# Expert tiles of a mixture layer: gate and up from exact float32 products to three split f32r products

**Profiler page.** How to read it: one execution, slowest core, us unless ns; L and a number is a source line. 1 busy time by engine, 2 the same in 40 slices (tenths; PEclk the granted TensorE clock), 3 DMA queues, 4 the chain that set the end, 5 groups by cost and what they waited for, 6 DMA issues and landing times.

```text
span 2147.4 us, 39428 instructions
## 1 busy us (share of the span) xinstructions
PE 1996.0 (93%) x14894; PEld 1338.8 (62%) x14895; DVE 1258.1 (59%) x2577; ACT 1027.4 (48%) x1932; POOL 151.6 (7%) x219
## 2 busy tenths in 40 slices
PE   3679999999999999999999998989899999999898
PEld 2366665786665876666876664867744444444676
DVE  7757778766778766777766777663322222222466
ACT  3326877536777536777536778311122222222121
POOL 0000000000000000000000000035400000000553
PEclk9879999999999999999999999989989999999999
DMA  5133111234111243111252120379732222222686
GB/s 175 61 133 106 54 60 60 73 128 124 42 60 60 74 152 120 44 38 60 89 169 87 41 90 21 113 269 390 276 98 88 90 94 89 88 89 87 214 264 208
DMA packets 149613, 245.82 MB, mean 114 GB/s; under 512 B 19392, under 2 KB 69184, under 8 KB 147408
## 3 DMA queue, kind: packets, MB, share of 16 engines
q1 hardware_dynamic: 127472, 196.41, 27.8%
q0 software_dynamic: 10240, 33.56, 4.6%
q10 hardware_dynamic: 11744, 13.67, 1.8%
HBM read 155.45 MB, written 88.15 MB: 113 GB/s over the span
## 4 chain that ended last, share of the span: by engine, by line
PE 68%; DVE 14%; ACT 8%; issue 6%; DMA 3%; POOL 0%; SPq 0%; ACTq 0%; DVEq 0%; POOLq 0%
PE psS L2032 11%; PE psV L882 8%; PE psQ L917 6%; PE psS L1017 6%; PE psT L2056 6%; PE psS L852 5%; PE psS L1975 5%; PE psV L894 4%; ACT rs L597 2%; DVE E L1249 2%; ACT E L575 2%; PE psV L1017 2%; PE psV L2020 2%; DMA xres<-x_rows 1%; PE psT L936 1%
## 5 line engine op out<-in xcount | busy, mean ns | idle before, releaser
L1249 DVE TENSOR_TENSOR E<-E,EB 128x1024 f32<-128x1024 f32 (+3 forms) x384 | 358.2, 954 | 135.4 <-ACT E L575 134.2
L575 ACT ACTIVATE E<-psS,negc 128x1024 f32<-128x1024 f32 (+1 forms) x320 | 326.8, 1023 | 104.6 <-PE psS L852 101.0
L882 PE MATMUL psV<-E,V 128*32 128x512 f32 (+3 forms) x3072 | 287.9, 492 | 1.9 <-DVE E L1249 1.8
L852 PE MATMUL psS<-QT,KT 64*128 64x512 f32 (+3 forms) x2304 | 259.1, 360 | 5.3 <-ACT E L575 5.3
L2032 PE MATMUL psS<-wgu,xeT 128*128 x576 | 259.1, 593 | 0.0
L852 PEld LDWEIGHTS psS<-QT,KT 64*128 64x128 f32 x2304 | 186.3, 187 | 56.0 <-issue 20.5
L597 ACT ACTIVATE rs<-den 32x256 f32<-32x256 f32 x512 | 211.4, 413 | 6.2
L917 PE MATMUL psQ<-Wst,xnTh 128*128 128x256 f32 x896 | 178.2, 297 | 10.6 <-DVE qn L1285 8.2
L2190 DVE TENSOR_TENSOR lh<-psS,lh 128x256 f32<-128x256 f32 x72 | 30.5, 424 | 242.8 <-ACT lh L1927 242.8
L2032 PEld LDWEIGHTS psS<-wgu,xeT 128*128 128x128 f32 x576 | 103.9, 190 | 103.4 <-issue 103.3
L917 PEld LDWEIGHTS psQ<-Wst,xnTh 128*128 128x128 f32 x896 | 140.0, 193 | 34.9 <-issue 19.1
(11 more groups left out here) (320 smaller groups left out, 3419.0 us busy)
## 6 DMA issues: line engine op xcount, KB each, us to landing
EB<-bias_rows SPq DMA_DIRECT2D x32, 1024.0 KB, 6.2
sorted_rows<-zero SPq DMA_DIRECT2D x4, 4608.0 KB, 22.7
xe<-sorted_rows SPq DMA_DIRECT2D x72, 256.0 KB, 2.7
expert_rows<-yo SPq DMA_DIRECT2D x72, 256.0 KB, 2.0
Wst<-wq_parts SPq DMA_DIRECT2D x16, 1024.0 KB, 8.3
xtok<-in_x SPq DMA_DIRECT2D x8, 1024.0 KB, 10.0
xt<-in_x SPq DMA_DIRECT2D x32, 256.0 KB, 3.0
x_rows<-y SPq DMA_DIRECT2D x32, 256.0 KB, 2.0
```

The lines of the kernel that those rows point to most:

```text
L575: act.activation(E[:, F % 4, :, 0:w], psS[F % 2][:, :, 0:w], ACT.Exp, bias=sb["negc"][:]).then_inc(e["exp_made"], 1)
L852: ins = pe.matmul(psS[F % 2][:, h, at:at + w], KT[rows, ks, j * P:(j + 1) * P], QT[rows, n % 2, qs, q:q + w], start=(s == 0), stop=(s == 2))
L882: pe.matmul(psV[rows, 0, q - 512 * c:q - 512 * c + w], V3[:, j, QD * x:QD * (x + 1)], E[:, F % 4, h, at:at + w], start=False, stop=(f + 1 ...
L1249: ins = dve.tensor_tensor(E[:, F % 4, :, at:at + w], E[:, F % 4, :, at:at + w], EB[n % 2][:, :, q - P * j:q - P * j + w], ALU.mult)
```

**Timings so far.**

- time, median of 3 runs: 2148.05 us (2142.42 to 2148.41)
- the profiled execution's own time / its span: 2149.15 us / 2147.4 us
- mean granted TensorE clock: 0.974 of full speed
- PE busy: 1996.0 us (93%)
- PE weight load busy: 1338.8 us (62%)
- DVE busy: 1258.1 us (59%)
- ACT busy: 1027.4 us (48%)
- expert loop (first `T` to last `gu`): about 1559 to 1986 us
- gate and up products of the experts, busy: 259.1 us

**Task.**

```python
x = x + attention_layer(x, ...)
logits = (x @ wt.T + repeat(g @ wg.T)) / 2
topk_w, topk_idx = top_k(softmax(logits), 2)      # 8 experts
topk_w = topk_w / (topk_w.sum(-1) + 1e-20)
gp = leaky(einsum('th,ehm->etm', x, w_gate))      # h = 512, m = 256
up = einsum('th,ehm->etm', x, w_up)
y_all = einsum('etm,emh->eth', gp * up, w_down)
y = (y_all[topk_idx, row] * topk_w).sum(1)
p = leaky(x @ sw_gate) * (x @ sw_up) @ sw_down    # shared expert, m = 512
x = x + y + p
```

**Patch.** The gate and up products of an expert tile become twelve f32r products instead of four float32 ones. The picked weights (128 partitions x 2048 elements) are split per tile, in two halves of two k blocks: ScalarE copies a half rounded (`wh0`, `wh1`) and VectorE subtracts the copy from the whole (`wl0`, `wl1`), each half in a buffer of its own (`wc0`, `wc1`); the transposed rows are split in the same way (`xTc`, `xl`). The expert number is read into a register on ScalarE, VectorE and TensorE, ahead of the wait that follows. A round's order is now the order in which the steps are listed, and every product lies one round later; in TensorE's round the row transposes follow the down product. The gate and up weights of six experts are loaded earlier by SyncE. The first products of the shared expert's second half no longer stand between the last rounds, and the conversion of their rows waits for the last expert product. Beside it a few steps of the attention's schedule and of its start are placed elsewhere, and two of each four residual sums of the last part are made ahead of the gathered rows' sums.

```diff
...
-    place("xe", [P, 2, D], offset=kt)
-    place("xeT", [P, 2, KD, P], offset=kt + 4096)
-    place("heT", [P, 2, MD // P, P], offset=kt + 8192)
+    place("wc0", [P, 2, 2, 512], F32R, offset=kt)
+    place("xe", [P, 2, D], offset=kt + 8192)
+    place("xeTh", [P, 2, KD, P], F32R, offset=kt + 12288)
+    place("wc1", [P, 2, 2, 512], F32R, offset=q)
+    place("xeTl0", [P, KD, P], F32R, offset=gt)
+    place("xeTl1", [P, KD, P], F32R)
+    place("heT", [P, 2, MD // P, P], offset=wk + 4096)
...
-        for lag in range(deep, -1, -1):
-            t = i - lag
-            if isinstance(t, int) and not 0 <= t < count:
-                continue
-            for n in steps:
-                if lags[n] == lag:
-                    steps[n](t, (t if isinstance(t, int) else r - lag) % unroll)
+        for n in steps:
+            t = i - lags[n]
+            if not isinstance(t, int) or 0 <= t < count:
+                steps[n](t, (t if isinstance(t, int) else r - lags[n]) % unroll)
...
-MOE_CREDITS = dict(xT_made=2, xT_copied=2, g_used=2, hT_made=2, h_copied=1, dn_made=2, yo_made=4, noted=1)
-LAG = dict(load=0, T=0, xTc=0, gu=1, tl=1, lh=1, T2=2, hTc=2, dn=3, yc=3, store=4)
-LEAD = 4
+MOE_CREDITS = dict(xT_made=2, xT_copied=2, x_split=2, gu_half=1, g_used=2, hT_made=2, h_copied=1, dn_made=2, yo_made=4, noted=1)
+LAG = dict(load=0, T=0, xTc=0, xl=0, wh0=1, wh1=1, wl0=1, wl1=1, gu=2, tl=2, lh=2, T2=3, hTc=3, dn=4, yc=4, store=5)
+LEAD = 6
...
-            act.wait_ge(m["ysh_made"], HALF)
+            act.wait_ge(m["gu_made"], SLOTS)
...
+        def gate_up_weights(x, up):
+            w, n = ("w_up", MD) if up else ("w_gate", 0)
+            sp.dma_start(sb["wgu"][:, x, :, n:n + MD], a[w][x].rearrange("(k p) n -> p k n", p=P)).then_inc(m["w_exp"], 16)
...
+        for x in range(NE - 2):
+            for up in range(2):
+                gate_up_weights(x, up)
...
-                if i == HALF - 2:
+                if i == HALF - 4:
                     for u in range(2):
                         first_load(u)
+                residual(i + 2)
...
-            act.wait_ge(c["g_used"], i + 1)
+            if not isinstance(i, int) or i >= 2:
+                act.wait_ge(m["gu_made"], value(act, i - 1))
...
+        def split_first(i, r):
+            if isinstance(i, int) and i == 0:
+                act.wait_ge(m["w_exp"], 48 * NE)
+                act.wait_ge(m["gs_made"], 2 * NG)
+            picked.append(act.value_load(slei[0:1, bass.ds(i, 1)], min_val=0, max_val=NE - 1))
+            act.wait_ge(c["gu_half"], i + 1)
+            act.activation(wch[0][:, 0].rearrange("p k n -> p (k n)"),
+                           wgu[:, bass.ds(picked[0], 1), 0:2, :].rearrange("p a k n -> p (a k n)"), ACT.Copy).then_inc(m["w_hi"], 1)
+
+        def split_second(i, r):
+            if isinstance(i, int) and i == 0:
+                act.wait_ge(m["ysh_made"], HALF)
+            if not isinstance(i, int) or i >= 1:
+                act.wait_ge(m["gu_made"], value(act, i))
+            act.activation(wch[1][:, 0].rearrange("p k n -> p (k n)"),
+                           wgu[:, bass.ds(picked.pop(), 1), 2:4, :].rearrange("p a k n -> p (a k n)"), ACT.Copy).then_inc(m["w_hi"], 1)
...
-        pipelined(act, dict(xTc=xTc, tl=tls, yc=yc), SLOTS, 2, LAG, head=next_half)
+        pipelined(act, dict(yc=yc, wh0=split_first, tl=tls, wh1=split_second, xTc=xTc), SLOTS, 2, LAG, tail=next_half)
...
-                pe.wait_ge(m["w_exp"], 48 * NE)
                 pe.wait_ge(m["h_made"], HALF - 1 + i)
-            pe.wait_ge(c["xT_copied"], i + 3)
+            pe.wait_ge(c["x_split"], i + 3)
             pe.wait_ge(c["g_used"], i + 1)
-            x = picked.pop() if picked else expert(i)
-            for k in range(KD):
-                ins = pe.matmul(G[u], xeT[:, u, k, :], wgu[:, bass.ds(x, 1), k, :].rearrange("p a n -> p (a n)"),
-                                start=(k == 0), stop=(k == KD - 1))
-            ins.then_inc(m["gu_made"], 1)
+            for half in range(2):
+                pe.wait_ge(m["w_lo"], value(pe, i * 2 + KD + 2 + half + 1))
+                for k in range(2):
+                    kk = 2 * half + k
+                    for s, (x_, w_) in enumerate(PROD):
+                        ins = pe.matmul(G[u], (xeTh[:, u], xeTl[u][:])[x_][:, kk, :], wch[half][:, w_, k, :],
+                                        start=(kk + s == 0), stop=(kk == KD - 1 and s == 2))
+                ins.then_inc(m["gu_made"] if half else c["gu_half"], 1)
...
+            x = expert(i)
             pe.wait_ge(c["h_copied"], i + 2)
             pe.wait_ge(c["yo_made"], i + 4)
-            x = expert(i)
-            if not isinstance(i, int) or i + 2 < SLOTS:
-                picked.append(expert(i + 2))
...
-        pipelined(pe, dict(T=T, gu=gu, T2=T2, dn=dn), SLOTS, 2, LAG, head=last_down, tail=next_half)
+        pipelined(pe, dict(dn=dn, T=T, T2=T2, gu=gu), SLOTS, 2, LAG, head=last_down)
         for g in range(NG // 2, NG):
-            for q in range(3 if g == NG // 2 else 0, 4):
+            for q in range(4):
...
+        def x_part(i, r):
+            u = r % 2
+            dve.wait_ge(c["xT_copied"], i + 3)
+            dve.tensor_tensor(xeTl[u][:].rearrange("p k t -> p (k t)"), A[u], xeTh[:, u].rearrange("p k t -> p (k t)").bitcast(F32),
+                              ALU.subtract).then_inc(c["x_split"], 1)
+
+        picked = []
+
+        def part(i, half, x):
+            dve.wait_ge(m["w_hi"], value(dve, i * 2 + KD + 2 + half + 1))
+            dve.tensor_tensor(wch[half][:, 1].rearrange("p k n -> p (k n)"),
+                              wgu[:, bass.ds(x, 1), 2 * half:2 * half + 2, :].rearrange("p a k n -> p (a k n)"),
+                              wch[half][:, 0].rearrange("p k n -> p (k n)").bitcast(F32), ALU.subtract).then_inc(m["w_lo"], 1)
+
+        def part_first(i, r):
+            picked.append(dve.value_load(slei[0:1, bass.ds(i, 1)], min_val=0, max_val=NE - 1))
+            part(i, 0, picked[0])
+
+        def part_second(i, r):
+            part(i, 1, picked.pop())
...
+        pipelined(dve, dict(hTc=hTc, wl0=part_first, lh=lhs, wl1=part_second, xl=x_part), SLOTS, 2, LAG, head=last_sums, tail=next_half)
...
+            k = 4 * (g - NG // 2)
+            for u in range(2):
+                add(HALF + k + u)
             for u in range(4):
-                last(4 * (g - NG // 2) + u)
+                if u >= 2:
+                    add(HALF + k + u)
+                last(k + u)
...
```

More of the change, by code:

```diff
@@ L106, in arena @@
     place("eT", [P, S], F32R)
-    place("gout", [P, D])
+    gt = place("gout", [P, D])
     r = place("rs0", [P, S])
@@ L204 @@
          (2, "mid"): (("den", 0),), (2, "end"): (("hi_o", 1), ("rx1", -2)), (3, "mid"): (("r0", 0),), (3, "end"): (("rx0", -1),),
-         (4, "mid"): (("rx1", -1),), (5, "mid"): (("rx0", 0),), (5, "end"): (("den", 1),), (6, "pre"): (("rx1", 0),),
+         (4, "mid"): (("rx1", -1),), (5, "mid"): (("rx0", 0),), (5, "end"): (("den", 1), ("rx1", 0)),
          (6, "mid"): (("r0", 1),), (7, "mid"): (("den", 2), ("rx0", 1)), (7, "end"): (("r0", 2),), (8, "mid"): (("rx1", 1),)}
@@ L214 @@
 DVE_TAIL = {(0, "pre"): (("nrm", 7),), (0, "end"): (("lgc", 6), ("lgc", 7))}
-DVE_D = {(0, "end"): (("ev", -1),), (1, "end"): (("lo_o", 0), ("rr", -1)), (2, "pre"): (("ev", 0),),
+DVE_D = {(0, "end"): (("ev", -1),), (1, "pre"): (("norm", -3),), (1, "end"): (("lo_o", 0), ("rr", -1)), (2, "pre"): (("ev", 0),),
          (2, "end"): (("lo_o", 1),), (3, "mid"): (("norm", -2),), (3, "end"): (("rr", 0),), (5, "pre"): (("norm", -1),), (5, "end"): (("ev", 1),),
-         (6, "end"): (("rr", 1),), (7, "pre"): (("ev", 2),), (7, "mid"): (("norm", 0),), (8, "pre"): (("rr", 2),), (9, "pre"): (("norm", 1),)}
-DVE_L = {(9, "mid"): (("norm", 2),)}
+         (6, "end"): (("rr", 1),), (7, "pre"): (("ev", 2),), (7, "mid"): (("norm", 0),), (8, "pre"): (("rr", 2),)}
+DVE_L = {(9, "pre"): (("norm", 1),), (9, "mid"): (("norm", 2),)}
 DVE_Q = {(2, "end"): (("red", 0),), (3, "pre"): (("qn", 0),), (4, "end"): (("red", 1),), (5, "pre"): (("qn", 1),),
@@ L302, in attention @@
     pM = psQ[:, 0:NTT]
-    s_rows, s_gain, s_b1, s_g1, s_cond, s_gn, s_W, s_mask, s_wg = (
-        sem("s_" + n) for n in ("rows", "gain", "b1", "g1", "cond", "gn", "W", "mask", "wg"))
+    s_rows, s_gain, s_b1g1, s_cond, s_gn, s_W, s_mask, s_wg = (
+        sem("s_" + n) for n in ("rows", "gain", "b1g1", "cond", "gn", "W", "mask", "wg"))
     s_w1, s_w2, s_late, s_wo = sem("s_w1"), sem("s_w2"), sem("s_late"), sem("s_wo")
@@ L407, in _ @@
             sp.dma_start(gn[:], a["g_norm"].rearrange("(k p) -> p k", p=P), allow_slow_non_contiguous=True).then_inc(s_gn, 16)
-            sp.dma_start(rows["b1"][:], bcast(a["b1"], D)).then_inc(s_b1, 16)
-            sp.dma_start(rows["g1"][:], bcast(a["g1"], D)).then_inc(s_g1, 16)
+            sp.dma_start(rows["b1"][:], bcast(a["b1"], D)).then_inc(s_b1g1, 16)
+            sp.dma_start(rows["g1"][:], bcast(a["g1"], D)).then_inc(s_b1g1, 16)
```

(78 more changed lines are left out.)

**Effect.** New time over old: 0.9762, so faster.

The changed kernel takes 2096.59 us (2093.87 to 2097.72, 4 runs) against 2148.23 us of the kernel before in the same comparison (2142.42 to 2150.09, 4 runs): a ratio of 0.9762, 95% interval 0.9746 to 0.9779, or 51.6 us less. The forecast was 2101 us.

What follows compares the result with a forecast made beforehand. The prediction took TensorE to bound the loop over 72 expert tiles, busy 100 of 100 us. Its sum was 2148 - 52 + 4 + 6 - 5 = 2101 us, between 2086 and 2128.

Steps and rivals of the forecast that it cites:

- it would wait at no weight half: Expert loop: copy and subtraction of a weight half, 2.28 us, fit into 3.73 us of TensorE's other work.
- VectorE's added 2.4 us a tile: Expert loop: two subtractions of 1.22 us per tile, with VectorE's total of 4.37 us staying under 5.09.
- TensorE alone would still set the period: Expert loop: TensorE still sets the tile's period, then about 5.09 us, with 0.05 us a tile allowed.
- The saving on TensorE: Gate and up product: twelve f32r products take 2.72 us instead of 3.44, saving 0.72 us a tile, 52 us over 72.
- the slack of VectorE: Expert loop: slack about 0.7 us less register load and waits; allowance 0.05 us a tile, 4 us more.
- strongest way to slower: Expert loop: copy and subtraction not overlapped, 2.28 us exposed a tile, about 2260 us; chance of slower 0.05.
- Filling and draining: Ends of the expert loop: deeper pipeline, next half's conversion behind the last product, 6 us more.
- The earlier moves: Outside the expert loop: earlier residual sums and moves in the attention give back about 5 us.

Runs made afterwards that it cites:

- small splits: Changed kernel with each tile's copies and subtractions cut to 256 columns (first tile whole), without expert-number register loads on ScalarE and VectorE: 2084.97 us.

**Why the prediction was right, and where its terms were off.**

**The main cause** is the form of the product, in a loop that TensorE bounds. With only the gate and up products put back to float32, and their expert number still read ahead, the kernel took 2137.2 us against 2096.6 us: 40.6 of the 51.6 us. Four float32 products of 512 columns took 3.44 us, twelve f32r products 2.85 us; the period of a tile went from 5.81 to 5.24 us, and 71 periods give 40 us. That TensorE bounded the loop before, that it would wait at no weight half, and that VectorE's added 2.4 us a tile would mostly hide, held. That TensorE alone would still set the period did not.

**The saving on TensorE was sized nearly right.** Forecast were 0.72 us a tile, from f32r products of the shared expert. TensorE's own sum is 5.11 us when nothing holds it back (measured with small splits: 2085.0 us), so 0.70 us, or 50 us in all. The block of twelve takes 2.82 to 2.85 us and not 2.72, as the first two products behind the short transposes take 0.55 us; the step from the hidden transposes to the product is shorter by 0.08 us in return. The Trainium skill ("FP8 and Floating Point Precision", section "TensorE Precision Notes") counts four passes through the array for a true float32 product; this case's trace is near that with 0.86 us for a float32 product against 0.227 us for an f32r one, a factor of 3.8.

**The term that was mis-sized is the slack of VectorE.** The prediction counted VectorE's busy time, 4.37 us of 5.09, and allowed 0.05 us a tile, 4 us. It was the wrong sum to count. The prediction also checked a wait, copy and subtraction in 2.28 us against 3.73 us of other work on TensorE, but ended it at the subtraction and left out what VectorE has to do next. What matters is one chain through three engines: the first half product ends, ScalarE copies the next weights (1.06 us), VectorE subtracts (1.22 us), only then makes the hidden rows' products (two of 0.42 us), and only then can TensorE transpose the hidden rows and begin the next product. That chain took 5.24 us, 0.13 us over TensorE's sum, so it set the period. With copies and subtractions at full size, but without expert numbers read on ScalarE and VectorE, the period was 5.12 us and the time 2086.9 us (9.5 of the 9.7 us came off between the first and the last down product); with one subtraction made twice, 1.3 us more in that chain, the period was 6.49 us and the time 2187.8 us (a single execution), at a VectorE that was busy for 81 of 100 us. The chain cost 9.7 us where 4 were allowed. The prediction's strongest way to slower, that the splits are exposed as VectorE's order delays them, named this place: 0.13 us a tile were exposed and not 2.28 us. The margin was thin, for with 1.3 us more on VectorE the kernel is slower than before.

**Filling and draining** was forecast at 6 us more and came out as less. To the first down product the kernel is 3.8 us shorter, and from the last one to the end 4.4 us, with the shared products that moved counted alike. The first of the two is not the deeper pipeline's alone: with float32 products put back in it, that stretch took 177.5 us, against 172.4 us in the changed kernel and 176.2 us before. In the 28 us after the last down product TensorE was busy 22.8 us at a mean granted clock of 0.88 before, and 27.8 us at 1.00 after:

```profile
2000.70:2029.00 28.30, 22.78 (x84) 17.48 (x83) 18.97 (x28) 7.38 (x13) 20.66 (x25) 0.88 0.81 265
```

```profile
1942.80:1971.00 28.20, 27.83 (x122) 22.53 (x120) 13.47 (x20) 7.61 (x13) 20.31 (x26) 1.00 0.79 262
```

Before, two blocks of the shared expert's products stood between the last expert products, and the third, behind the last down product, then waited 2.6 us for the hidden rows of the first (start us, us, and in brackets idle time and releaser); a microsecond later the granted clock was 0.50 for about 3 us:

```profile
2003.94 0.50 PE L1975 MATMUL psS<-far,sguh 128*128 128x512 f32 x1 [2.62 <-DVE lh L2159]
...
2005.00:2008.00 3.00, 3.00 (x9) 2.35 (x8) 2.25 (x4) 0.67 (x2) 2.67 (x3) 0.50 0.99 372
```

Three f32r products took 1.28 us there, against 0.69 us at a granted clock of 1.00. After, all four blocks come together behind the last tile without a pause. In the runs with float32 products or with the outer moves put back this stretch of 28 us is as in the changed kernel (27.8 us busy at 1.00), so neither of these makes it. That it is the new place of the shared products is read from the traces; no run put it back alone. The prediction saw only the latency that the new place would expose.

**The earlier moves** were forecast at 5 us and measured at 4.3 us: with all of them put back the kernel took 2100.9 us. But it was the attention and the start that gave them. The residual sums ahead of the gathered rows, which the prediction counted in, gave nothing: 153.2 us from the last down product to the end with them, 152.8 us without.

Put together: 50 less on TensorE, 10 given back by the chain, 4 from the moves, and about 7 from filling, draining and the last stretch (the 3.8 and 4.4 us above, less 1.2 us by which the loop with its last rounds, 38.8 us, stays behind 40), which makes 51 of the measured 51.6 us. The forecast of 2101 us was only 4 us off partly by luck: the chain's error (6 us too little), the products' (2 us too much saved) and the moves' (1 us too much) were outweighed by that of filling and draining (13 us the other way).

**What to carry to other kernels.**

Where a float32 product bounds a loop and two other engines have time, three f32r products are worth trying, also for weights that are only known at run time; but add up the chain from the freed buffer through every engine back to the product, in the order in which each engine has its steps, not only each engine's busy time. Here both came within 0.13 us of each other, and whatever is added in front of the step that others wait for comes out in full. And read a register that picks data well before the instruction that uses it: directly before the product it cost 43 us in 72 tiles.

**What the runs showed of the hardware that was not expected.**

- A register read directly in front of TensorE's product left it idle: 0.76 us instead of 0.22 us between the hidden transposes and the product, 2180.0 us instead of 2137.2 us for the whole kernel. The read's load alone took 0.30 to 0.59 us on TensorE's queue. Read two rounds ahead it cost nothing that can be seen.
- A copy or subtraction whose address comes from a register started 0.13 and 0.14 us after what it waited for; with a fixed address, and without the register load, 0.03 to 0.04 us. The read was over about 2 us earlier; in front of the copy stood a register step of 46 ns, in front of the subtraction one of 57 ns. Where ScalarE had other work right before it, as ahead of the second copy, the difference does not show (1.05 us both times, begun 0.10 us before the end of the step ahead).
- A TensorE that shows 100 of 100 us busy can still be held back: in the changed kernel the busy share is 100%, and yet 0.13 us a tile, 9.7 us in all, came off when the chain was made shorter. Records of products overlap, so I read it as a short wait that vanishes under the tail of the record before. In this trace only the start times show it.
- The first two f32r products behind two short float32 transposes took 0.55 us, others 0.46 us, also where nothing was waited for. The Trainium skill ("TensorE: Matmul & The Clock Gate", section "Back-to-back issue gap") gives 518 cycles for an isolated product of 512 columns, which is 0.216 us at 2.4 GHz, near this case's 0.227 us. The same section names about 131 ns in a sustained stream; of the products here with 128 x 128 weights and 512 columns none came near that, the shortest step being 0.223 us.
